# Top-k attention: the third mask tile moved to POOL, chunks and exponentials one place later

## The chip, the cores and the metric

The kernel runs on one core of a Trainium2 chip. The metric is device time in microseconds, the median of three runs of the kernel before: 4678.31 us (4674.05 to 4680.01).

The engines are written as the profile writes them: PE (TensorE), DVE (VectorE), ACT (ScalarE), POOL (GpSimd) and SP (SyncE, which only issues transfers here). Each has an instruction stream of its own and runs it in order; they meet through semaphores.

## The reference

Two batches of 2304 tokens with 512 channels go through a block: 1x1 convolutions give q, k and v in 8 heads of 64; each row of scores keeps its 128 largest values, and the rest is masked ahead of the softmax; then an output projection, and two convolutions with batch norms. The part that is changed is this one:

```python
scores = jnp.einsum('bhnd,bhmd->bhnm', q, k) * DHEAD ** (-0.5)
kth = jax.lax.top_k(scores, TOPK)[0][..., -1:]
masked = jnp.where(scores >= kth, scores, jnp.finfo(scores.dtype).min)
attn = jax.nn.softmax(masked, axis=-1)
o = jnp.einsum('bhnm,bhmd->bhnd', attn, v)
```

## The kernel before

The program is a chain of stages: projections, a guess of each row's threshold, attention (`attend`), output projection, and the two convolutions. Only `attend` is touched.

**Units and windows.** Attention works on 96 units. A unit is 384 query rows of one head, as three tiles of 128 rows by 2304 keys. Each engine runs the same sequence of windows, numbered k, and in window k works on several units at once: the scores of unit k+1 are made and kept, the thresholds of units k and k+1 are searched, the largest marked values of unit k-1 are picked out, and unit k-2 is masked, exponentiated and multiplied with the values. Nothing schedules this: the order on each engine is the order in which its `window(k)` is written, and a wait at one instruction holds back all that stands behind it on that engine.

**What one window holds, by engine.**

- PE: `score` makes half a tile of scores in `ps_s` (six matmuls, six halves a window; there is one set of three banks, so half n+1 waits until DVE has kept half n). `turned_scores(u, p)` makes chunk p of a unit's scores again, with keys on the partitions, adds the row shift, and adds the mask with matmuls against a unit matrix; there are nine chunks, in two banks `ps_t`. `weighted(u, p)` multiplies an exponentiated chunk with the values. `turn_maxima` turns the row maxima; `tally` sums over rows the flags that say whether each row's threshold was found.
- ACT: nine passes over a tile that mark and count the scores above a threshold (`count_tile`), nine exponentials of a chunk (`exp_pair`), one mask of a tile (`mask_last`, a steep ReLU in bf16), `make_shift` (copies the turned maxima beside the queries) and `move_out`.
- DVE: six `keep_half` (scores from PSUM to SBUF, with their maxima), three `lower` (adds marks and scores into `low`, so that only the marked ones stay), twelve maxima over segments (`largest`), `merge`, `judge`, then `take_verdict` (reads what `tally` gave), `settle` (repairs rows whose threshold wasn't found, which is rare) and two masks of a tile in fp8 (L1091).
- POOL: `start_search`, two rounds of `move_threshold` and `place_ranks`, all on 128 x 3 to 128 x 48 elements.

**Names used below.** `settled` is the semaphore that DVE raises when a unit's thresholds are final (L1106); the masks follow it. `make_shift` of unit k-1 ends with `shift_made`, and `score(k+2, 0)` waits for it (L737). `tally(k-1)` (L789) is waited for by `take_verdict(k-1)` at the head of DVE's next window (L1073), ahead of `keep_half`, `largest(0)`, `settle` and the masks.

Of the kernel before, what the change touches and what calls it, by code (L numbers as in the profile page):

```python
# [440 lines left out]
SLOTS = RING * UNIT  # L441
# [14 lines left out]
NEAR_TILES = UNIT - 1  # L456
# [3 lines left out]
def attend(nc, t, first_t, span):  # L460
# [12 lines left out]
    with ctx:  # L473
# [9 lines left out]
        marks = sb("marks", [P, SLOTS, N], FP8)  # L483
        steep_marks = sb("steep_marks", [P, 2, N], BF16)
        low = sb("low", [P, N])
# [59 lines left out]
        masked = stream("masked", RING * NEAR_TILES)  # L545
        settled = stream("settled")
        last_masked = stream("last_masked", RING)
# [35 lines left out]
        def kept_scores(u, j):  # L583
            return scores[j][:, u % KEPT_RINGS[j]]

# [72 lines left out]
        def _(pool):  # L658
# [10 lines left out]
            def start_search(u, turn):  # L669
                a = u % RING  # L670
                cols = bass.ds(u * UNIT if turn is None else turn * (CYCLE * UNIT) + u * UNIT, UNIT)
                pool.wait_ge(masked.sem, upto(masked, u - RING, NEAR_TILES, NEAR_TILES - 1, turn))
# [10 lines left out]
            def move_threshold(u, r, turn):  # L683
# [4 lines left out]
                nc.gpsimd.tensor_tensor(now[:, a, :, 0], ends[:, a, :, 0, 0], workplaces[0][3][:], ALU.subtract).then_inc(placed[r + 1].sem, 1)  # L688

# [33 lines left out]
        def _(pe):  # L723
# [21 lines left out]
            def turned_scores(u, p, turn):  # L745
# [11 lines left out]
                if p == 0:  # L757
                    pe.wait_ge(masked.sem, upto(masked, u, NEAR_TILES, NEAR_TILES - 1, turn))
                    pe.wait_ge(last_masked.sem, upto(last_masked, u, 1, 0, turn))
                    wait_apart(pe)  # L760
                for c in range(2):
                    for j in range(NEAR_TILES):
                        nc.tensor.matmul(bank[:, c, j * P:(j + 1) * P], marks[:, u % RING * UNIT + j, chunks[c]], unit8[:], start=False, stop=False)  # L763
                    last = nc.tensor.matmul(bank[:, c, NEAR_TILES * P:UQ], steep_marks[:, u % 2, chunks[c]], minus_unit[:], start=False, stop=True)  # L764
# [26 lines left out]
            def window(k, turn):  # L791
                def both(p):
                    if there(k - 2, turn):
                        weighted(k - 2, p, turn)
                        if p + 2 < CHUNK_PAIRS:
                            turned_scores(k - 2, p + 2, turn)
# [876 lines left out]
```

## Time and profile before

| | |
|---|---|
| median of three runs | 4678.31 us |
| the profiled execution's own time | 4679.59 us |
| its span in the trace | 4677.9 us |
| granted TensorE clock, mean | 0.958 |
| PE busy | 4113.5 us (88%) |
| DVE busy | 3626.9 us (78%) |
| ACT busy | 3196.6 us (68%) |
| POOL busy | 1274.1 us (27%) |

The shares are over the whole program. Attention lies between about 450 and 3610 us of the span, and the shares of one window there are in the section of rows. A row of a timeline gives the start in us from the span's start, the duration, the engine, the line in the kernel, the operation, what it writes and reads, and in brackets how long its engine stood idle ahead of it and for whom. Rows of equal form that follow each other are merged, and their number stands behind the x.

### The profile page before, as it was taken

To read this page: it belongs to the slowest core of one execution; us is meant where nothing else is said; L and a number is where in the kernel's file an instruction comes from. 1 tells how busy PE (TensorE), PEld (TensorE's weight loads), DVE (VectorE), ACT (ScalarE), POOL (GpSimd) and SP (SyncE) were. 2 spreads that over 40 slices of the span, in tenths; PEclk is the share of its full clock that TensorE was granted. 3 is DMA by queue.
4 is the path that set the end of the run, shared out by engine and by line. 5 is a ranking of instruction groups with operands and counts; after the bars stand their busy time and mean duration, and the time that the engine had idled before them with its cause. 6 is when DMAs were issued, how large, how long until landed. Compare 5 with 4: busy or idle time off the path is not lost. (4 is left out here: it accounts for less than half of the span.)

```text
span 4677.9 us, 78727 instructions
## 1 busy us (share of the span) xinstructions
PE 4113.5 (88%) x22836; PEld 3144.6 (67%) x22836; DVE 3626.9 (78%) x6897; ACT 3196.6 (68%) x3382; POOL 1274.1 (27%) x3450
## 2 busy tenths in 40 slices
PE   8997699999979999999777999997999679998996
PEld 7884566666656666666555666665665568887996
DVE  5555799999989999999898999998997443335455
ACT  1221799999979999999677999997997234440002
POOL 0000344434433444343333343442442210000000
PEclk9997699999989999999889999998999889998998
DMA  5442112102112020211101012110110752325334
GB/s 175 158 146 65 43 29 48 46 27 48 33 36 48 25 49 25 49 45 29 41 22 43 26 45 49 28 47 22 45 29 12 200 145 110 112 108 178 94 94 175
DMA packets 253461, 321.54 MB, mean 69 GB/s; under 512 B 105936, under 2 KB 237360, under 8 KB 247792
## 3 DMA queue, kind: packets, MB, share of 16 engines
q1 hardware_dynamic: 241168, 286.83, 21.7%
q0 software_dynamic: 4832, 19.40, 1.3%
q10 hardware_dynamic: 6912, 9.44, 0.6%
q8 instruction: 167, 2.74, 0.2%
q14 instruction: 382, 3.13, 0.2%
HBM read 202.04 MB, written 113.54 MB: 67 GB/s over the span
## 5 line engine op out<-in xcount | busy, mean ns | idle before, releaser
L843 ACT ACTIVATE marks<-scores,now 128x2304 fp8e5<-128x2304 f32 x864 | 1909.6, 2210 | 157.0 <-DVE scores L912 136.1
L774 PE MATMUL ps_o<-probs,vals 128*65 128x384 f32 x3456 | 1263.1, 488 | 8.0 <-ACT probs L850 7.9
L740 PE MATMUL ps_s<-keys,q_rows 128*128 128x384 f32 x3456 | 797.3, 367 | 215.5 <-ACT q_cols L861 105.9
L912 DVE TENSOR_SCALAR_CACHE_REDUCE scores<-ps_s 128x1152 f32<-128x1152 f32 x576 | 776.8, 1349 | 93.8 <-PE ps_s L740 93.5
L740 PEld LDWEIGHTS ps_s<-keys,q_rows 128*128 128x128 f32 x3456 | 605.9, 195 | 333.0 <-ACT q_cols L861 147.8
L753 PE MATMUL ps_t<-q_cols,keys 128*128 128x384 f32 x1728 | 787.1, 456 | 14.7 <-issue 14.7
L940 DVE MAX8 segment_top<-low 128x8 f32<-128x576 f32 x1152 | 787.5, 745 | 3.0 <-issue 2.6
L933 DVE SCALAR_TENSOR_TENSOR low<-marks,scores 128x2304 f32<-128x2304 fp8e5 x288 | 735.7, 2554 | 22.7 <-issue 20.5
L850 ACT ACTIVATE probs<-ps_t 128x768 f32<-128x768 f32 x864 | 690.3, 799 | 30.1 <-PE ps_t L764 27.7
L774 PEld LDWEIGHTS ps_o<-probs,vals 128*65 128x65 f32 x3456 | 435.3, 137 | 350.2 <-issue 322.5
L756 PE MATMUL ps_t<-q_cols,keys_one 66*128 66x384 f32 x1728 | 589.1, 341 | 0.0
L763 PE MATMUL ps_t<-unit,marks 128*128 128x128 fp8e5 x3456 | 394.0, 223 | 155.3 <-DVE marks L1091 155.3
L595 POOL TENSOR_SCALAR now<-count 128x3 f32<-128x3 f32 x192 | 40.7, 212 | 1618.5 <-ACT marks L843 1618.5
L763 PEld LDWEIGHTS ps_t<-unit,marks 128*128 128x128 fp8e5 x3456 | 234.6, 98 | 307.2 <-issue 307.2
L753 PEld LDWEIGHTS ps_t<-q_cols,keys 128*128 128x128 f32 x1728 | 331.4, 192 | 142.5 <-issue 141.4
L756 PEld LDWEIGHTS ps_t<-q_cols,keys_one 66*128 66x128 f32 x1728 | 330.6, 191 | 88.6
L764 PE MATMUL ps_t<-minus_unit,steep_marks 128*128 128x128 bf16 x1728 | 336.5, 220 | 0.0
L856 ACT ACTIVATE steep_marks<-scores,steep_kth 128x2304 bf16<-128x2304 f32 x96 | 213.0, 2218 | 171.6 <-DVE steep_kth L1106 171.6
L1568 ACT ACTIVATE y<-ebank,bias 128x384 f32 x48 | 24.0, 582 | 395.6 <-PE ebank L1556 395.6
L1425 DVE BATCH_NORM_STATS2 stats<-h 128x6 f32<-128x512 f32 x144 | 96.9, 691 | 252.8 <-ACT h L1400 252.1
L1556 PE MATMUL ebank<-h_hi,w_hi 128*128 128x384 f32 x768 | 258.2, 336 | 22.0 <-DVE h_lo L1594 19.7
L1091 DVE TENSOR_SCALAR marks<-scores,kth 128x2304 fp8e5<-128x2304 f32 x192 | 262.7, 1409 | 0.0
(243 smaller groups left out, 6665.2 us busy)
## 6 DMA issues: line engine op xcount, KB each, us to landing
scratch_h<-h SPq DMA_DIRECT2D x16, 2304.0 KB, 7.6
h_raw<-scratch_h SPq DMA_DIRECT2D x192, 192.0 KB, 2.4
q_rows<-scratch_q_hi SPq DMA_DIRECT2D x192, 96.0 KB, 2.4
q_rows<-scratch_q_lo SPq DMA_DIRECT2D x192, 96.0 KB, 2.5
q_cols<-scratch_q_hi SPq DMA_DIRECT2D x192, 96.0 KB, 2.4
x_raw<-in_x POOLq DMA_DIRECT2D x12, 768.0 KB, 5.5
scratch_q_hi<-part_hi SPq DMA_DIRECT2D x48, 192.0 KB, 1.9
scratch_q_lo<-part_lo SPq DMA_DIRECT2D x48, 192.0 KB, 1.9
```

The lines of the kernel that those rows point to most:

```text
L740: last = nc.tensor.matmul(ps_s[:, c, 0:UQ], q_rows[:, u % 2, part, j * P:(j + 1) * P], keys[:, u // UNITS_PER_HEAD % 2, (h * 3 + c) * UQ:( ...
L753: nc.tensor.matmul(bank[:, c, 0:UQ], keys[:, head, chunks[c]], q_cols[:, u % 2, 0], start=True, stop=False)
L756: nc.tensor.matmul(bank[:, c, 0:UQ], keys_one[:, head, chunks[c]], q_cols[0:D + 2, u % 2, 1], start=False, stop=False)
L763: nc.tensor.matmul(bank[:, c, j * P:(j + 1) * P], marks[:, u % RING * UNIT + j, chunks[c]], unit8[:], start=False, stop=False)
L764: last = nc.tensor.matmul(bank[:, c, NEAR_TILES * P:UQ], steep_marks[:, u % 2, chunks[c]], minus_unit[:], start=False, stop=True)
L774: last = nc.tensor.matmul(ps_o[0:D + 1, 0:UQ], vals[:, head, 2 * p + c], probs[:, (u * CHUNK_PAIRS + p) % 2, c], start=p == 0 and c == 0, ...
L843: nc.scalar.activation(marks[:, u % RING * UNIT + j], kept_scores(u, j), ACT.Sign, bias=now[:, u % RING, j, 0:1], scale=-1.0, accum_out=co ...
L850: nc.scalar.activation(probs[:, n], ps_t[n][:, :, 0:UQ], ACT.Exp, scale=1.0 / RANGE).then_inc(exped.sem, 1)
L912: nc.vector.tensor_scalar(kept_scores(u, j)[:, h * (N // 2):(h + 1) * (N // 2)].rearrange("p (c x) -> p c x", c=3), ps_s[:, :, 0:UQ], 1.0, ...
L933: nc.vector.scalar_tensor_tensor(low[:], marks[:, u % RING * UNIT + j], 0.0, kept_scores(u, j), ALU.min, ALU.add).then_inc(own.sem, own.one())
L940: last = nc.vector.max(segment_top[:, j, s], low[:, s * SEGMENT:(s + 1) * SEGMENT])
L1091: nc.vector.tensor_scalar(marks[:, u % RING * UNIT + j], kept_scores(u, j), kth[:, u % 2, j:j + 1], MASKED, ALU.is_lt, ALU.mult, saturate= ...
```

## The change

DVE masks one tile of three instead of two (tile 0, in fp8), ACT masks tile 1 in place of tile 2, and POOL masks tile 2 into a new bf16 buffer. POOL's mask stands in window k behind `start_search(k+1)` and ahead of `move_threshold(k, 1)`; it waits for `settled` and for the last chunk of the unit before. PE's first chunk of a unit now waits for three masks of three engines.

On PE, chunks and weighted sums stand one place later: a window opens with `score(k+1, 2)` and then chunk 0, the last weighted sum of a unit falls into the window after, and `weighted` and `turned_scores` alternate in another order. On ACT, the exponentials stand one count later. The marks of tiles 1 and 2 are kept for three units instead of four.

```diff
+            def mask_on_pool(u, turn):
+                pool.wait_ge(settled.sem, upto(settled, u, 1, 0, turn))
+                pool.wait_ge(turned.sem, upto(turned, u - 1, CHUNK_PAIRS, CHUNK_PAIRS - 1, turn))
+                wait_apart(pool)
+                nc.gpsimd.tensor_scalar(pool_marks[:], kept_scores(u, POOL_TILE), kth[:, u % 2, POOL_TILE:POOL_TILE + 1], -MASKED,
+                                        ALU.is_lt, ALU.mult).then_inc(pool_masked.sem, 1)
...
                 if there(k + 1, turn):
                     start_search(k + 1, turn)
+                if there(k - 2, turn):
+                    mask_on_pool(k - 2, turn)
                 if there(k, turn):
                     move_threshold(k, 1, turn)
...
-                    pe.wait_ge(masked.sem, upto(masked, u, NEAR_TILES, NEAR_TILES - 1, turn))
-                    pe.wait_ge(last_masked.sem, upto(last_masked, u, 1, 0, turn))
+                    pe.wait_ge(masked.sem, upto(masked, u, 1, 0, turn))
+                    pe.wait_ge(steep_masked.sem, upto(steep_masked, u, 1, 0, turn))
+                    pe.wait_ge(pool_masked.sem, upto(pool_masked, u, 1, 0, turn))
...
-                if there(k - 2, turn):
-                    turned_scores(k - 2, 0, turn)
                 score_if(k + 1, 2)
-                if there(k - 2, turn):
-                    turned_scores(k - 2, 1, turn)
-                both(0)
+                turned_if(0)
+                weighted_if(k - 3, 8)
+                turned_if(1)
                 score_if(k + 1, 3)
-                both(1)
+                weighted_if(k - 2, 0)
+                turned_if(2)
                 score_if(k + 1, 4)
-                both(2)
+                weighted_if(k - 2, 1)
+                turned_if(3)
                 score_if(k + 1, 5)
-                both(3)
-                both(4)
+                weighted_if(k - 2, 2)
+                turned_if(4)
+                weighted_if(k - 2, 3)
+                turned_if(5)
                 turn_maxima(k - 1, turn)
-                if there(k - 2, turn):
-                    weighted(k - 2, 5, turn)
                 score_if(k + 2, 0)
-                if there(k - 2, turn):
-                    turned_scores(k - 2, 7, turn)
+                weighted_if(k - 2, 4)
+                turned_if(6)
                 if there(k - 1, turn):
                     tally(k - 1, turn)
-                both(6)
-                both(7)
+                weighted_if(k - 2, 5)
+                turned_if(7)
                 score_if(k + 2, 1)
-                both(8)
+                weighted_if(k - 2, 6)
+                turned_if(8)
+                weighted_if(k - 2, 7)
...
-                    if i == 0:
-                        if there(k - 3, turn):
-                            exp_pair(k - 3, CHUNK_PAIRS - 1, turn)
-                        if there(k - 2, turn):
-                            mask_last(k - 2, turn)
-                        if there(k - 3, turn):
-                            move_out(k - 3, turn)
+                    if i < 2 and there(k - 3, turn):
+                        exp_pair(k - 3, CHUNK_PAIRS - 2 + i, turn)
+                    if i == 0 and there(k - 2, turn):
+                        mask_last(k - 2, turn)
+                    if i == 2 and there(k - 3, turn):
+                        move_out(k - 3, turn)
                     if i == 7 and there(k - 1, turn):
                         make_shift(k - 1, turn)
-                    if i and there(k - 2, turn):
-                        exp_pair(k - 2, i - 1, turn)
+                    if i > 1 and there(k - 2, turn):
+                        exp_pair(k - 2, i - 2, turn)
...
-                    for j in range(NEAR_TILES):
-                        mask(k - 2, j, turn)
+                    mask(k - 2, 0, turn)
```

On PE, between the turned maxima and the tally of a window, this stood before. `round_unit,neg_max` are the maxima, `keys,q_rows` is `score(k+2, 0)`, `ps_t` a chunk, `ps_o` a weighted sum, `verdict,one_each` the tally:

```order
L783 MATMUL ps_s<-round_unit,neg_max 2x128 x3
L774 MATMUL ps_o<-probs,vals 65x384 x2
L740 MATMUL ps_s<-keys,q_rows 128x384 x6
L753 MATMUL ps_t<-q_cols,keys 128x384
L756 MATMUL ps_t<-q_cols,keys_one 128x384
...
L763 MATMUL ps_t<-unit,marks 128x128 x2
L764 MATMUL ps_t<-minus_unit,steep_marks 128x128
...
L789 MATMUL ps_s<-verdict,one_each 1x3
```

One weighted sum stood ahead of the score, and one chunk between the score and the tally. In the changed kernel the same place reads so:

```order
L799 MATMUL ps_s<-round_unit,neg_max 2x128 x3
L755 MATMUL ps_s<-keys,q_rows 128x384 x6
L790 MATMUL ps_o<-probs,vals 65x384 x2
L768 MATMUL ps_t<-q_cols,keys 128x384
L771 MATMUL ps_t<-q_cols,keys_one 128x384
...
L778 MATMUL ps_t<-unit,kept_marks 128x128
L779 MATMUL ps_t<-minus_unit,steep_marks 128x128
L780 MATMUL ps_t<-minus_unit,pool_marks 128x128
...
L805 MATMUL ps_s<-verdict,one_each 1x3
```

The weighted sum has gone from ahead of the score to between the score and the tally; the chunk still stands there.

On DVE, behind `settle`, this stood before (`steep_kth` raises `settled`; `marks<-scores,kth` is a mask, `scores,half_max` a `keep_half`, `low` a `lower`):

```order
L1106 TENSOR_SCALAR steep_kth<-kth 128x1
L1091 TENSOR_SCALAR marks<-scores,kth 128x2304 x2
L912 TENSOR_SCALAR scores,half_max<-ps_s 128x1152
L933 SCALAR_TENSOR_TENSOR low<-marks,scores 128x2304
L912 TENSOR_SCALAR scores,half_max<-ps_s 128x1152
```

and this stands there now:

```order
L1122 TENSOR_SCALAR steep_kth<-kth 128x1
L1107 TENSOR_SCALAR kept_marks<-scores,kth 128x2304
L929 TENSOR_SCALAR scores,half_max<-ps_s 128x1152
L950 SCALAR_TENSOR_TENSOR low<-search_marks,scores 128x2304
L929 TENSOR_SCALAR scores,half_max<-ps_s 128x1152
```

One of the two masks has gone. On POOL, between `start_search` and `move_threshold`, the changed kernel has the mask; before, `now<-first_t` was followed by `now<-count`:

```order
L684 COPY now<-first_t 128x3
L700 TENSOR_SCALAR pool_marks<-scores,kth 128x2304
L601 TENSOR_SCALAR now<-count 128x3
L603 TENSOR_TENSOR to_point<-now,ends 128x12
```

POOL's largest instruction in attention had 48 elements a row, this one has 2304.

## Rows read from the trace of the kernel before

**Rows 1.** One window: length, busy PE, PEld, DVE, ACT, POOL, clock, DMA share.
```profile
2026.20:2057.10 30.90, 28.84 (x169) 20.26 (x168) 29.39 (x56) 29.48 (x30) 12.57 (x35) 1.00 0.10 28
```

**Rows 2.** DVE's waits from 1400 to 1700 us: sum, times, longest.
```profile
DVE scores L912 <- PE ps_s L740: 4.7, 10, 0.5
```

**Rows 3.** DVE's timeline over one window.
```profile
2013.40 0.08 DVE L912 DVE_READ_ACCUMULATOR scores<-ps_s 128x1 f32 x1
...
2019.20 2.56 DVE L933 SCALAR_TENSOR_TENSOR low<-marks,scores 128x2304 f32<-128x2304 fp8e5 x1
2021.88 0.15 DVE L1074 CAST all_verdict<-ps_s 1x3 int32<-1x3 f32 x1
...
2026.03 0.13 DVE L1106 TENSOR_SCALAR steep_kth<-kth 128x1 f32<-128x1 f32 x1
2026.08 1.41 DVE L1091 TENSOR_SCALAR marks<-scores,kth 128x2304 fp8e5<-128x2304 f32 x1
2027.41 1.42 DVE L1091 TENSOR_SCALAR marks<-scores,kth 128x2304 fp8e5<-128x2304 f32 x1
...
2030.01 2.55 DVE L933 SCALAR_TENSOR_TENSOR low<-marks,scores 128x2304 f32<-128x2304 fp8e5 x1
...
2044.25 0.08 DVE L912 DVE_READ_ACCUMULATOR scores<-ps_s 128x1 f32 x1
```

**Rows 4.** The verdict's reads in the groups of instructions: busy, mean ns, idle before.
```profile
L1074 DVE CAST all_verdict<-ps_s 1x3 int32<-1x3 f32 x96 | 14.0, 146 | 16.2 <-PE ps_s L789 11.1
```

**Rows 5.** ACT's timeline over the same window.
```profile
2013.58 2.22 ACT L843 ACTIVATE marks<-scores,now 128x2304 fp8e5<-128x2304 f32 x1 [0.67 <-DVE scores L912]
...
2026.28 2.22 ACT L856 ACTIVATE steep_marks<-scores,steep_kth 128x2304 bf16<-128x2304 f32 x1 [0.36 <-DVE steep_kth L1106]
...
2037.85 2.22 ACT L843 ACTIVATE marks<-scores,now 128x2304 fp8e5<-128x2304 f32 x1 [0.29 <-DVE scores L912]
...
2044.43 2.22 ACT L843 ACTIVATE marks<-scores,now 128x2304 fp8e5<-128x2304 f32 x1 [0.68 <-DVE scores L912]
```

**Rows 6.** PE's timeline: score, chunk and tally, and a weighted sum with its chunk.
```profile
2019.34 1.32 PE L740 MATMUL ps_s<-keys,q_rows 128*128 128x384 f32 x6 [1.08 <-ACT q_cols L861]
2020.50 0.34 PE L753 MATMUL ps_t<-q_cols,keys 128*128 128x384 f32 x1
...
2021.66 0.19 PE L789 MATMUL ps_s<-verdict,one_each 128*1 128x3 f32 x2
...
2035.84 1.45 PE L774 MATMUL ps_o<-probs,vals 128*65 128x384 f32 x4
2036.84 0.63 PE L753 MATMUL ps_t<-q_cols,keys 128*128 128x384 f32 x1
...
2038.16 1.30 PE L740 MATMUL ps_s<-keys,q_rows 128*128 128x384 f32 x6
```

**Rows 7.** POOL's timeline in the same window.
```profile
2019.42 2.39 POOL L610 TENSOR_TENSOR part<-part,width 128x3 f32<-128x3 f32 x1
...
2025.31 0.19 POOL L678 COPY now<-first_t 128x3 f32 x1
```

**Rows 8.** POOL and DVE side by side in the output projection (timeline).
```profile
3655.01 1.32 POOL L1219 TENSOR_TENSOR o_raw<-o_raw,one_over 128x384 f32<-128x384 f32 x1
3655.65 1.09 DVE L1281 TENSOR_TENSOR o_lo<-o_raw,o_hi 128x384 fp32r<-128x384 f32 x1 [0.18 <-ACT o_hi L1246]
...
3658.20 0.56 DVE L1281 TENSOR_TENSOR o_lo<-o_raw,o_hi 128x384 fp32r<-128x384 f32 x1 [0.17 <-ACT o_hi L1246]
```

**Rows 9.** POOL's lines by size: duration in ns, least/median/most.
```profile
L661 POOL TENSOR_SCALAR_AFFINE_SELECT unit<-unit x1: 295/295/295, 434.4 to 434.4; 128x128 f32<-128x128 f32 x1
L360 POOL TENSOR_SCALAR_AFFINE_SELECT unit<-unit x1: 204/204/204, 385.8 to 385.8; 32x32 f32<-32x32 f32 x1
L1219 POOL TENSOR_TENSOR o_raw<-o_raw,one_over x48: 993/1306/1363, 3653.1 to 3800.3; 128x384 f32<-128x384 f32 x48
L688 POOL TENSOR_TENSOR now<-ends,part x192: 194/198/2437, 478.4 to 3573.0; 128x3 f32<-128x3 f32 x192
```

More of the change, by code:

```diff
@@ L440 @@
 RING = 4
-SLOTS = RING * UNIT
+SEARCH_RING = 3
 KEPT_RINGS = (4, 3, 3)
@@ L455 @@
 STEEP = 2.0 ** 80
-NEAR_TILES = UNIT - 1
+STEEP_TILE, POOL_TILE = 1, 2
 CHUNK_PAIRS = TILES // 2
@@ L544, in attend @@
         agreed = stream("agreed")
-        masked = stream("masked", RING * NEAR_TILES)
+        masked = stream("masked", RING)
         settled = stream("settled")
-        last_masked = stream("last_masked", RING)
+        steep_masked = stream("steep_masked", RING)
+        pool_masked = stream("pool_masked", RING)
         turned = stream("turned", RING * CHUNK_PAIRS)
@@ L671, in start_search @@
                 cols = bass.ds(u * UNIT if turn is None else turn * (CYCLE * UNIT) + u * UNIT, UNIT)
-                pool.wait_ge(masked.sem, upto(masked, u - RING, NEAR_TILES, NEAR_TILES - 1, turn))
+                pool.wait_ge(masked.sem, upto(masked, u - RING, 1, 0, turn))
                 wait_apart(pool)
@@ L791, in window, with turned_if, weighted_if @@
             def window(k, turn):
-                def both(p):
+                def turned_if(p):
                     if there(k - 2, turn):
-                        weighted(k - 2, p, turn)
-                        if p + 2 < CHUNK_PAIRS:
-                            turned_scores(k - 2, p + 2, turn)
+                        turned_scores(k - 2, p, turn)
+                def weighted_if(u, p):
+                    if there(u, turn):
+                        weighted(u, p, turn)
                 def score_if(u, half):
@@ L842, in count_tile @@
                     wait_apart(act)
-                nc.scalar.activation(marks[:, u % RING * UNIT + j], kept_scores(u, j), ACT.Sign, bias=now[:, u % RING, j, 0:1], scale=-1.0,
+                nc.scalar.activation(marks_of(u, j), kept_scores(u, j), ACT.Sign, bias=now[:, u % RING, j, 0:1], scale=-1.0,
                                      accum_out=count[:, u % RING, j:j + 1], saturate=False).then_inc(counted[r].sem, 1)
@@ L855, in mask_last @@
                 wait_apart(act)
-                nc.scalar.activation(steep_marks[:, u % 2], kept_scores(u, NEAR_TILES), ACT.Relu,
-                                     bias=steep_kth[:, u % 2:u % 2 + 1], scale=-STEEP).then_inc(last_masked.sem, 1)
+                nc.scalar.activation(steep_marks[:, u % 2], kept_scores(u, STEEP_TILE), ACT.Relu,
+                                     bias=steep_kth[:, u % 2:u % 2 + 1], scale=-STEEP).then_inc(steep_masked.sem, 1)
             def make_shift(u, turn):
@@ L890, in _ @@
             own = Own(own_dve)
-            for st in (kept, shift_made, masked, last_masked, out_moved):
+            for st in (kept, shift_made, masked, steep_masked, pool_masked, out_moved):
                 dve.sem_inc(st.sem, st.open)
@@ L906, in keep_half @@
                 if h == 0:
-                    if j < NEAR_TILES:
-                        dve.wait_ge(masked.sem, upto(masked, u - KEPT_RINGS[j], NEAR_TILES, j, turn))
-                    else:
-                        dve.wait_ge(last_masked.sem, upto(last_masked, u - KEPT_RINGS[j], 1, 0, turn))
+                    done = pool_masked if j == POOL_TILE else steep_masked if j == STEEP_TILE else masked
+                    dve.wait_ge(done.sem, upto(done, u - KEPT_RINGS[j], 1, 0, turn))
                 dve.wait_ge(scored.sem, upto(scored, u, 2 * UNIT, half, turn))
@@ L932, in lower @@
                 wait_apart(dve)
-                nc.vector.scalar_tensor_tensor(low[:], marks[:, u % RING * UNIT + j], 0.0, kept_scores(u, j), ALU.min, ALU.add).then_inc(own.sem, own.one())
+                nc.vector.scalar_tensor_tensor(low[:], marks_of(u, j), 0.0, kept_scores(u, j), ALU.min, ALU.add).then_inc(own.sem, own.one())
                 took["low"] = own.n
@@ L1105, in window @@
                     settle(k - 2, turn)
-                    nc.vector.tensor_scalar(steep_kth[:, k % 2:k % 2 + 1], kth[:, k % 2, NEAR_TILES:UNIT], STEEP, None, ALU.mult).then_inc(settled.sem, 1)
-                    for j in range(NEAR_TILES):
-                        mask(k - 2, j, turn)
+                    nc.vector.tensor_scalar(steep_kth[:, k % 2:k % 2 + 1], kth[:, k % 2, STEEP_TILE:STEEP_TILE + 1], STEEP, None, ALU.mult).then_inc(settled.sem, 1)
+                    mask(k - 2, 0, turn)
                 if new:
```

18 lines of the change are left out of this document (11 added, 7 removed).

## The prediction

> **What bounds the kernel now.** I read the busy times of one window of attention first. Of 30.90 us PE is busy 28.84, ACT 29.48, DVE 29.39, POOL 12.57, at full granted clock [rows 1]: three engines are nearly full, so shares don't name the bound. The waits do. DVE, over 300 us, waits only for score halves, 4.7 us in 10 waits of at most 0.5 [rows 2], and that is a loop of its own (it frees the banks that PE refills). ACT waits three times in a window, always for DVE: 0.36 us for `settled`, 0.29 and 0.67 for kept scores [rows 5]. So DVE's own sequence sets the window.
>
> The reader should then look for what is tied with it. In DVE's timeline the verdict is read at 2021.88, right behind `lower`, which ends at 2019.20 + 2.56 = 2021.76 [rows 3]; PE's tally, whose result is read there, started at 2021.66 [rows 6]. Over the program the verdict's reads waited 11.1 us for PE in 96 units [rows 4]. So a second path reaches the same instruction with no slack: end of the last kept half, ACT's count (it starts at 2013.58, after a wait for just that half) and `make_shift`, PE's `score(k+2, 0)`, one chunk, tally. Both take 2021.88 - 2013.48 = 8.40 us. From the verdict to the end of the next last half DVE takes 2044.33 - 2021.88 = 22.45 [rows 3]. A window is 8.40 + 22.45 = 30.85 us.
>
> **The change, part by part.**
>
> *DVE loses a mask.* Two masks start 1.33 us apart [rows 3], so a mask in DVE's line costs 1.33: -1.33 a window.
>
> *PE puts a weighted sum between score and tally.* Before, the tally is one chunk behind the score: 2021.66 - 2020.50 = 1.16 us. Now a weighted sum (2036.84 - 2035.84 = 1.00) stands between, and a chunk behind a weighted sum takes 2038.16 - 2036.84 = 1.32 [rows 6]. The tally falls 1.00 + 1.32 - 1.16 = 1.16 us later behind the same start: the score still waits for `make_shift`, whose place behind ACT's eighth count is unchanged. The weighted sum came out of a place where it cost nothing, in front of that score, where PE stood idle 1.08 us all the same [rows 6]. Behind the verdict on DVE stand `keep_half`, `largest`, `settle`, the masks, and by `settled` ACT's and POOL's masks. No slack is there, so the verdict is 1.16 us later: +1.16, and at least 1.0 if the 0.12 us between `lower`'s end and the read is room. A smaller DVE load does not shorten this path.
>
> *POOL gets the mask.* No row shows POOL on 2304 elements. From below: its two selects with a compare take 295 ns at 128 elements and 204 at 32, so 0.95 ns an element, and 0.295 + 2176 x 0.00095 = 2.36 us. From above: the two-input product takes 993 ns at 384, 194 at 3, so 2.10 ns an element and 0.993 + 1920 x 0.0021 = 5.02 us [rows 9]. I take 2.36, since the select reads one tensor and compares, as the mask does, and keep 5.02.
>
> POOL is idle from about 2025.5 [rows 7] and waits for `settled`. The same semaphore stands just ahead of DVE's own mask. Rows show what meets there: a three-element POOL instruction that started under `lower` took 2.39 us, to 2021.81, 0.05 behind `lower`'s end [rows 3, 7]; with 0.19 us of its own [rows 9] its work began 0.14 ahead of that end. The other way round, a DVE `o_lo` that takes 0.56 alone took 1.09 beside a POOL product that ran to 3656.33; it ended 0.41 behind that [rows 8], so 0.15 of it was already done while waiting. One engine's instruction holds the other's until it has finished.
>
> DVE's mask comes first (2026.08, before `settled` can reach POOL) and ends at 2027.49, so POOL starts working at 2027.35 and ends at 2027.35 + 2.36 = 2029.71. The `keep_half` between reads PSUM and leaves the gap in which POOL gets in. Then `lower(k-1, 1)` is due at 2030.01 - 1.33 = 2028.68 and is held 2029.71 - 2028.68 - 0.15 = 0.88 us: +0.88. Bounds: if DVE's mask, with one tensor input, does not hold POOL, POOL starts at about 2026.3, as ACT's mask does [rows 5], is done at 2028.66, and holds nothing (0); with 5.02 us for the mask it is 3.54.
>
> The Trainium skill, in SBUF — State Buffer, section "Who interferes with whom", says that VectorE and GpSimd share a port pair as an exclusive lock, taken for the whole instruction by whichever starts first, for VectorE instructions in a two-port mode or with two SBUF inputs. The rows of `lower` and `o_lo` agree for two inputs; for a mask in a two-port mode no run here shows it, and by the rule it is 0.88, without it 0.
>
> *What costs nothing.* ACT's sum is unchanged; of its chain from its mask to the count that waits for the last half, five counts, five exponentials, mask and move are the same in number. POOL's next search waits for the second count behind ACT's mask, three passes of 2.22 us behind 2026.28 [rows 5], so for 2032.9, and POOL is done with its mask at 2029.71. ACT's first exponential of the unit, which needs PE's first chunk and by it all three masks, stands behind that same count; PE needs about 1.5 us of the 3.2 between.
>
> **Sum.** 30.85 - 1.33 + 1.16 + 0.88 = 31.56 us a window, +0.71. Windows 2 to 94 hold all the units at work, 93 of them: +66 us. The profiled execution took 4679.6, so 4746; the median of the runs lies 1.3 below it: **4744 us**.
>
> **Rivals.**
>
> *POOL's mask is short, or nothing holds it.* Then DVE's loop is 30.68, and another loop binds: ACT from its mask to the count of the last half, 2044.43 - 0.68 - 0.29 - 2026.28 = 17.18 us without its waits; from that count to the verdict 8.30; verdict to mask 4.40 [rows 3, 5]: 29.88, and 1.16 for the tally, 31.04. +0.19 x 93 = +18: 4696 us. It decides when POOL takes under 1.84 us or starts with `settled`. For it: a mask with one tensor input is no `lower`. Against: the masks run at 1.41 us for 2304 elements, `lower` at 2.56, so the mask uses more of something.
>
> *POOL's mask is slow.* With 5.02 us the hold is 3.54: 34.22 a window, +3.37 x 93 = +313, 4991 us; halfway, 3.7 us, the hold is 2.22, +2.05 x 93 = +191, 4869 us. For it: a compare and a product follow each other in one instruction, and only two tiny rows give the low slope.
>
> The Trainium skill, GPSIMD Engine Reference, section "Performance pitfalls for Q7 kernels", gives 2.03 cycles an element for a compare and select that isn't unrolled, and 1.03 unrolled. At the 1.2 GHz of its specifications my estimate from these is 3.9 or 2.0 us for 2304 elements; the select's slope in the rows is nearer to the lower one. By 3.9 the hold is 2.42 and the time 4678.3 + 2.25 x 93 = 4888 us, by 2.0 it is 0.52 and 4711.
>
> *The gain comes through.* One mechanism: the tally still reaches DVE before `lower` ends, and POOL's mask lies in a gap of DVE's two-input instructions. Then ACT's loop without the tally's delay is the longest, 29.88: -0.97 x 93 = -90, 4588 us. It is decided at the tally: a delay above 1.16 us less what the window before has to spare kills it, and rows 4 say nothing is to spare.
>
> **How the numbers follow.** Forecast 0.42 (POOL's mask 1.9 to 2.8 us: hold 0.42 to 1.32, so 4702 to 4785); short or free mask 0.17; slow mask 0.27; gain 0.09; between the last two loops, within 0.2% of before, 0.05. A measurement of this kernel can tell about 0.2% (9 us) from no change. So faster 0.09, within 0.2% 0.05, slower 0.42 + 0.17 + 0.27 = 0.86. The range 4676 to 4905 leaves out the gain and most of "no change" below, and the upper third of the slow mask above.
>
> **What would show it.** In the profile after: the verdict's read waits about a microsecond for PE's tally in each window; the masked tile's instruction on POOL, from the end of DVE's mask, 2 to 3 us of work; the second `lower` longer than 2.55 us by the hold, the other two not; ACT idle longer at the count of the last half; windows of about 31.6 us. I would be wrong in the first step if the verdict waits for nothing, in the second if `lower` keeps its 2.55 us, and in the size if POOL's mask takes far more than 2.4 us.

## The result, and the profile after

The changed kernel takes 5501.0 us (median of four runs, 5495.2 to 5502.5), against 4679.2 for the kernel before: a ratio of 1.175, 95% interval 1.174 to 1.177. It is slower by 822 us, 8.8 us for each of the 93 full windows. The prediction had the sign right and the size wrong: it said 4744 us (+66), and its range ended at 4905. Nearly all the loss, 807 of the 822 us, lies between the first and the last read of the verdict, so in attention: they lie 3078.2 us apart before (526.1 to 3604.3) and 3884.9 after (527.0 to 4411.9).

One window of after, in the columns of [rows 1]. It is 39.88 us long where it was 30.90; ACT has the same work (29.55), and no engine is full any more:

```profile
2003.22:2043.10 39.88, 32.03 (x169) 22.04 (x168) 34.80 (x55) 29.55 (x31) 19.92 (x36) 0.89 0.37 80
```

DVE's 34.80 us of "busy" hold a stall, as the costliest groups of the page show (line, engine, operation, count, busy, mean ns, idle before):

```profile
L950 DVE SCALAR_TENSOR_TENSOR low<-search_marks,scores 128x2304 f32<-128x2304 fp8e5 x192 | 1085.8, 5655 | 0.2
L700 POOL TENSOR_SCALAR pool_marks<-scores,kth 128x2304 bf16<-128x2304 f32 x96 | 783.6, 8162 | 538.6 <-PE ps_t L780 410.2
```

POOL's mask takes 8.16 us in the mean, not 2.36, and ahead of it POOL sat idle 410 us for PE's last chunk. `lower`, 2.55 us before [rows 3], has a mean of 5.66 on this row, which holds two of a window's three. The timelines of one window show both. POOL, two masks in a row:

```profile
1991.42 8.07 POOL L700 TENSOR_SCALAR pool_marks<-scores,kth 128x2304 bf16<-128x2304 f32 x1 [3.49 <-PE ps_t L780]
2031.28 8.09 POOL L700 TENSOR_SCALAR pool_marks<-scores,kth 128x2304 bf16<-128x2304 f32 x1 [5.43 <-PE ps_t L780]
```

DVE around the verdict, the answer to [rows 3]:

```profile
2019.91 2.56 DVE L950 SCALAR_TENSOR_TENSOR low<-kept_marks,scores 128x2304 f32<-128x2304 fp8e5 x1
2025.18 0.15 DVE L1090 CAST all_verdict<-ps_s 1x3 int32<-1x3 f32 x1 [2.72 <-PE ps_s L805]
2029.26 0.12 DVE L1122 TENSOR_SCALAR steep_kth<-kth 128x1 f32<-128x1 f32 x1
2029.31 1.40 DVE L1107 TENSOR_SCALAR kept_marks<-scores,kth 128x2304 fp8e5<-128x2304 f32 x1
2031.91 9.20 DVE L950 SCALAR_TENSOR_TENSOR low<-search_marks,scores 128x2304 f32<-128x2304 fp8e5 x1
```

The verdict waits 2.72 us for the tally, and the second `lower` lasts 9.20 us, to 2041.11, 1.74 behind the end of POOL's mask (2031.28 + 8.09 = 2039.37). PE in the same window, and ACT's move of the finished unit:

```profile
2019.70 1.56 PE L755 MATMUL ps_s<-keys,q_rows 128*128 128x384 f32 x6 [2.38 <-ACT q_cols L881]
2024.96 0.19 PE L805 MATMUL ps_s<-verdict,one_each 128*1 128x3 f32 x2
2039.62 0.27 PE L778 MATMUL ps_t<-unit,kept_marks 128*128 128x128 fp8e5 x1 [5.46 <-POOL pool_marks L700]
```
```profile
2043.10 0.49 ACT L887 ACTIVATE out_rows<-ps_o 65x384 f32<-65x384 f32 x1 [6.29 <-PE ps_o L790]
```

Beside [rows 6], PE stands idle 2.38 us ahead of the score where it was 1.08, and the tally follows the score by 2024.96 - 2019.70 = 5.26 us where it was 2.32. The windows of 1 us show why (length, busy PE, PEld, DVE, ACT, POOL, granted clock, DMA):

```profile
2019.00:2020.00 1.00, 0.30 (x2) 0.30 (x3) 0.77 (x6) 0.95 (x4) 0.83 (x3) 1.00 0.07 22
2020.00:2021.00 1.00, 1.00 (x6) 0.96 (x5) 1.00 (x1) 1.00 (x2) 0.89 (x1) 0.81 0.00 0
2021.00:2022.00 1.00, 1.00 (x3) 0.46 (x2) 1.00 (x1) 1.00 (x1) 1.00 (x1) 0.50 0.00 0
...
2023.00:2024.00 1.00, 1.00 (x4) 0.70 (x3) 0.00 (x0) 0.00 (x0) 0.75 (x4) 0.50 0.00 0
2024.00:2025.00 1.00, 1.00 (x12) 0.73 (x10) 0.00 (x0) 0.00 (x0) 0.61 (x3) 0.99 0.00 0
```

Behind the longer idle stretch the granted clock falls to 0.50, the lower of the two levels (1.2 GHz), for about three microseconds, and the weighted sum and the chunk ahead of the tally run in it. It also falls in the wait for POOL's mask. A microsecond of PE's work behind the wait of 5.46 us above:

```profile
2040.00:2041.00 1.00, 1.00 (x6) 0.59 (x5) 1.00 (x1) 0.00 (x0) 1.00 (x1) 0.50 0.00 0
```

Behind all 25 such waits from 1400 to 2400 us PE's work runs at 0.50, for 4.6 us in the mean. The waits from 700 to 4200 us (sum, times, longest) sum up what is late:

```profile
ACT out_rows L887 <- PE ps_o L790: 535.3, 85, 8.4
PE ps_t L778 <- POOL pool_marks L700: 454.5, 85, 6.4
POOL pool_marks L700 <- PE ps_t L780: 358.3, 77, 5.5
...
DVE all_verdict L1090 <- PE ps_s L805: 181.9, 84, 3.3
```

PE waits for POOL's mask, and POOL's mask waits for PE's last chunk of the unit before: a loop that the prediction did not have.

### The profile page after: what moved, and what is told of

The parts are those of the page before. It is cut to its first block and busy times, and to the rows that moved or that the text cites. A ratio compares the mean times of both kernels' runs of the same rounds, so it can differ in the third digit from the quotient of the medians.

```text
span 5499.3 us, 78682 instructions
## 1 busy us (share of the span) xinstructions
PE 4390.9 (80%) x22836; PEld 3314.0 (60%) x22836; DVE 4099.4 (75%) x6801; ACT 3208.4 (58%) x3382; POOL 2006.4 (36%) x3546
## 3 DMA queue, kind: packets, MB, share of 16 engines
q8 instruction: 166, 2.72, 0.2%
## 5 line engine op out<-in xcount | busy, mean ns | idle before, releaser
L790 PE MATMUL ps_o<-probs,vals 128*65 128x384 f32 x3456 | 1453.0, 548 | 1.2 <-ACT probs L870 1.2
L863 ACT ACTIVATE search_marks<-scores,now 128x2304 fp8e5<-128x2304 f32 x576 | 1271.3, 2207 | 129.3 <-DVE scores L929 129.3
L950 DVE SCALAR_TENSOR_TENSOR low<-search_marks,scores 128x2304 f32<-128x2304 fp8e5 x192 | 1085.8, 5655 | 0.2
L700 POOL TENSOR_SCALAR pool_marks<-scores,kth 128x2304 bf16<-128x2304 f32 x96 | 783.6, 8162 | 538.6 <-PE ps_t L780 410.2
L768 PE MATMUL ps_t<-q_cols,keys 128*128 128x384 f32 x1728 | 899.6, 521 | 0.0
L778 PE MATMUL ps_t<-unit,kept_marks 128*128 128x128 fp8e5 x1728 | 375.6, 238 | 520.7 <-POOL pool_marks L700 520.7
L863 ACT ACTIVATE kept_marks<-scores,now 128x2304 fp8e5<-128x2304 f32 x288 | 636.0, 2208 | 43.7 <-DVE scores L929 24.1
L601 POOL TENSOR_SCALAR now<-count 128x3 f32<-128x3 f32 x192 | 175.2, 912 | 1170.9 <-ACT search_marks L863 1163.5
L778 PEld LDWEIGHTS ps_t<-unit,kept_marks 128*128 128x128 fp8e5 x1728 | 180.3, 104 | 683.4 <-issue 683.4
L780 PE MATMUL ps_t<-minus_unit,pool_marks 128*128 128x128 bf16 x1728 | 366.7, 234 | 0.0
```

What stands on the lines that cost most here:

```text
L700: nc.gpsimd.tensor_scalar(pool_marks[:], kept_scores(u, POOL_TILE), kth[:, u % 2, POOL_TILE:POOL_TILE + 1], -MASKED, ALU.is_lt, ALU.mult). ...
L768: nc.tensor.matmul(bank[:, c, 0:UQ], keys[:, head, chunks[c]], q_cols[:, u % 2, 0], start=True, stop=False)
L778: nc.tensor.matmul(bank[:, c, 0:P], kept_marks[:, u % RING, chunks[c]], unit8[:], start=False, stop=False)
L790: last = nc.tensor.matmul(ps_o[0:D + 1, 0:UQ], vals[:, head, 2 * p + c], probs[:, (u * CHUNK_PAIRS + p) % 2, c], start=p == 0 and c == 0, ...
L863: nc.scalar.activation(marks_of(u, j), kept_scores(u, j), ACT.Sign, bias=now[:, u % RING, j, 0:1], scale=-1.0, accum_out=count[:, u % RING ...
L950: nc.vector.scalar_tensor_tensor(low[:], marks_of(u, j), 0.0, kept_scores(u, j), ALU.min, ALU.add).then_inc(own.sem, own.one())
```

## The experiments

Every kernel was timed beside the kernel before, which gave 4681.5 to 4681.7 us.

**1. What costs time in POOL's mask, and what holds what.** A stage of its own behind the kernel: POOL alone in several forms, then POOL's mask beside one instruction of DVE, either one first.

```diff
+ g.tensor_scalar(dst16[:], src[:], edge[:, 0:1], 16384.0, ALU.is_lt, ALU.mult)      # and 1152, 256 columns
+ g.tensor_scalar(dst16[:], src[:], edge[:, 0:1], None, ALU.is_lt)
+ g.tensor_scalar(dst16[:], src[:], edge[:, 0:1], 2.0, ALU.subtract, ALU.mult)
+ g.tensor_copy(dst16[:], src[:])
...
+ # DVE beside POOL's mask: scalar_tensor_tensor, mask, tensor_scalar with accum_out, max
```

> The changed kernel with a stage of its own behind attention, in which POOL runs ten forms of an element-wise instruction alone, and then its mask four times behind and four times ahead of a DVE instruction on other data. Theory A (the compare is what makes POOL's mask slow): 8.0 us alone at 2304 elements, half at 1152, about 1.0 at 256; the two forms without a compare (subtract with mult, subtract with min) at 2.2 to 3 us, like the select's slope. Rival B (any two-operation tensor_scalar with a scalar read per partition costs 3.5 ns an element): all two-operation forms near 8 us and only the one-operation forms and the copy cheaper. Beside DVE: theory A and B alike expect that the mask and DVE's two-input instruction of 2.55 us hold each other until the first has finished (a two-input instruction that comes second lasts about 8 + 2.4 us); for DVE's mask in its faster form (1.41 us) the Trainium skill's rule on the shared port pair expects the same in both orders, and nothing for the accumulating form and the maximum (2.6 and about 2.5 us in both orders). Rival C: only two-input instructions are held, DVE's mask keeps 1.41 us beside POOL's.

POOL's timeline, alone (start, us), and last its mask behind an already running `lower` (L1691) and a DVE mask (L1693):

```profile
4463.35 8.04 POOL L1674 TENSOR_SCALAR p_dst<-p_src,p_edge 128x2304 bf16<-128x2304 f32 x1 [36.53 <-DVE p_tiny L1716]
...
4475.90 1.14 POOL L1676 TENSOR_SCALAR p_dst<-p_src,p_edge 128x256 bf16<-128x256 f32 x1 [0.17 <-POOL p_dst L1675]
4477.21 6.11 POOL L1677 TENSOR_SCALAR p_dst<-p_src,p_edge 128x2304 bf16<-128x2304 f32 x1 [0.17 <-POOL p_dst L1676]
4483.49 8.07 POOL L1678 TENSOR_SCALAR p_dst<-p_src,p_edge 128x2304 bf16<-128x2304 f32 x1 [0.17 <-POOL p_dst L1677]
...
4522.56 2.10 POOL L1683 CAST p_dst<-p_src 128x2304 bf16<-128x2304 f32 x1
...
4525.13 10.21 POOL L1691 TENSOR_SCALAR p_dst<-p_src,p_edge 128x2304 bf16<-128x2304 f32 x1 [0.43 <-DVE p_tiny L1719]
...
4535.82 9.07 POOL L1693 TENSOR_SCALAR p_dst<-p_src,p_edge 128x2304 bf16<-128x2304 f32 x1 [0.43 <-DVE p_tiny L1723]
```

DVE's timeline with POOL's mask first: a two-input instruction, a mask, the accumulating form that `keep_half` uses (here from SBUF), a maximum:

```profile
4562.17 9.66 DVE L1736 SCALAR_TENSOR_TENSOR p_low<-p_marks,p_src 128x2304 f32<-128x2304 fp8e5 x1 [5.99 <-POOL p_tiny L1702]
...
4572.15 9.14 DVE L1740 TENSOR_SCALAR p_dst<-p_src,p_edge 128x2304 fp8e5<-128x2304 f32 x1 [0.31 <-POOL p_tiny L1702]
...
4581.62 2.55 DVE L1744 TENSOR_SCALAR_CACHE_REDUCE p_low<-p_src 128x2304 f32<-128x2304 f32 x1 [0.33 <-POOL p_tiny L1702]
...
4589.77 2.56 DVE L1748 MAX8 p_low<-p_src 128x8 f32<-128x2304 f32 x1 [5.59 <-POOL p_tiny L1702]
```

The compare costs nothing of its own: without one (L1678) the time is the same, so Theory A fell and rival B held. A `tensor_scalar` of two operations takes (8.04 - 1.14) / 2048 = 3.37 ns an element, of one 6.11 us, a copy 2.10 us. A two-input instruction like `lower` and a mask on DVE hold POOL (10.21 and 9.07 us) and are held by it, so rival C fell; the accumulating form and the maximum do neither (POOL's mask keeps 8.04 us beside them).

**2. The order alone.** POOL's mask goes to DVE; the order of the changed kernel stays.

```diff
-                    mask_on_pool(k - 2, turn)
...
+                    nc.vector.tensor_scalar(pool_marks[:], kept_scores(k - 2, POOL_TILE), ..., -MASKED, ALU.is_lt, ALU.mult)
```

> The changed order on PE and ACT, but tile 2 masked by DVE again (bf16, into the same buffer), so POOL has no mask. Theory A (the length of POOL's mask and what it holds make the loss; the new order costs what the tally's delay costs): 30.85 + 1.16 = 32.0 us a window, about 107 us over the kernel before: 4770 to 4800 us, with the verdict's read waiting about 1.0 us for PE. Rival B (the new order itself starves PE and lowers its clock): over 5000 us.

4969.4 us, ratio 1.061 (1.060 to 1.063): +288 us with no mask on POOL at all. Neither theory held: the time lies between their ranges. DVE's timeline shows the late tally and a short wait for the last chunk:

```profile
1620.74 0.15 DVE L1088 CAST all_verdict<-ps_s 1x3 int32<-1x3 f32 x1 [2.66 <-PE ps_s L803]
1626.78 1.42 DVE L1124 TENSOR_SCALAR pool_marks<-scores,kth 128x2304 bf16<-128x2304 f32 x1 [0.52 <-PE ps_t L778]
```

**3. The same with an early tally**, directly behind the score.

```diff
                 score_if(k + 2, 0)
+                if there(k - 1, turn):
+                    tally(k - 1, turn)
                 weighted_if(k - 2, 4)
                 turned_if(6)
-                if there(k - 1, turn):
-                    tally(k - 1, turn)
```

> As the one before, and the tally moved to directly behind score(k+2, 0), ahead of the weighted sum and the chunk. Theory A: the verdict waits for nothing, DVE's own sequence binds again at 30.85 us: 4660 to 4695 us. Rival B (PE's new order costs in other places too, at ACT's seventh exponential): stays over 4740 us.

4956.1 us, ratio 1.058 (1.057 to 1.060): only 13 us better. The wait for the verdict is gone, and DVE's second mask waits instead for the last chunk (255 us in 79 times from 700 to 3700 us, from 40 in experiment 2). So all that PE does behind that score is late, not the tally alone. Theory A fell, and rival B held.

**4. The changed kernel with an early tally**, by the same edit.

> The changed kernel as it is, POOL's mask included, with only the tally moved to directly behind score(k+2, 0). Theory A (the hold and the tally's delay add up on DVE): the verdict's wait of 2.6 us a window goes, 37.3 us a window, about 5260 us. Rival B (PE, late and at the lower clock, binds by another way, ACT's exponential that waits 2.4 us among them): the wait moves to another instruction and the time stays over 5420 us.

5606.2 us, ratio 1.198 (1.196 to 1.200): slower than the change itself by 105 us, so Theory A fell and rival B held. In the window read, no `lower` is held (2.55 or 2.56 us each), and yet POOL's masks start 2036.05 - 1995.08 = 40.97 us apart, each waiting for the last chunk; PE then waits for POOL's mask, and DVE for PE's score halves (rows of POOL, PE and DVE):

```profile
2036.05 9.28 POOL L700 TENSOR_SCALAR pool_marks<-scores,kth 128x2304 bf16<-128x2304 f32 x1 [5.06 <-PE ps_t L780]
```
```profile
2004.62 0.27 PE L778 MATMUL ps_t<-unit,kept_marks 128*128 128x128 fp8e5 x1 [6.67 <-POOL pool_marks L700]
```
```profile
2010.43 1.36 DVE L929 TENSOR_SCALAR_CACHE_REDUCE scores<-ps_s 128x1152 f32<-128x1152 f32 x1 [9.13 <-PE ps_s L755]
```

Taking away one wait handed the time to the next, since the loop through POOL's mask and the nine chunks goes on. It is even 1.1 us longer than in the changed kernel, and POOL's row shows where: its mask now starts 1.34 us ahead of the end of a `lower` (2034.83 to 2037.39) and is held by it, so it takes 9.28 us where it took 8.07. Without the mask the loop is as long as in the changed kernel, 40.97 - 9.28 = 31.69 us against 39.86 - 8.07 = 31.79.

**5. The order with one weighted sum put back** (experiment 2, with chunk 4's sum ahead of the score again).

```diff
+                weighted_if(k - 2, 4)
                 score_if(k + 2, 0)
-                weighted_if(k - 2, 4)
```

> The new order with all three masks off POOL (DVE masks tiles 0 and 2), and the weighted sum of chunk 4 put back ahead of score(k+2, 0). Theory A (the moved weighted sum is the order's whole cost: without it PE stands idle 2.37 us there, its granted clock falls to 0.50, and score, chunk and tally run at half speed): PE idles about 1.1 us at the score, the clock stays at 1.00, the verdict waits for nothing, and the window is 30.9 us again: 4670 to 4710 us. Rival B (the rest of the order costs: exponentials one count later, chunk 8 late): 4850 us or more, with PE's clock at 1.00 at the score and a wait for chunk 8 at DVE's second mask.

4732.9 us, ratio 1.011 (1.009 to 1.013): 237 of the 288 us are gone by one moved call, and PE's idle time at the score is 1.09 us again at full clock. The 51 us left lie between the theories' bounds, so neither held in full; DVE's second mask still waits 40 us for the last chunk there, a wait that this stand-in for POOL's mask brings with it.

**6. A short pass in place of POOL's mask.** Waits, place and buffer are as in the changed kernel; the marks are a copy of the scores, so nothing of tile 2 is masked.

```diff
-                nc.gpsimd.tensor_scalar(pool_marks[:], kept_scores(u, POOL_TILE), kth..., -MASKED, ALU.is_lt, ALU.mult)
+                nc.gpsimd.tensor_copy(pool_marks[:], kept_scores(u, POOL_TILE))
```

> The changed kernel with POOL's mask replaced by a plain copy of the scores into the same buffer (what it computes is not the mask; its waits and its place are the same). Alone on POOL such a copy took 2.10 us, close to the 2.36 us of the prediction. Theory A (the mask's length makes 5501 us; the order costs what the run with the order alone cost): the window is that run's 33.97 us, less a DVE mask of 1.33, and up to 0.9 for a short hold: 32.6 to 33.5 us, 4845 to 4930 us. Rival B (the prediction's own sum holds once the mask is short): 30.85 - 1.33 + 1.16 + 0.62 = 31.30 us, 4720 us.

4884.7 us, ratio 1.043 (1.042 to 1.045). Theory A held, and rival B's 4720 us fell. With a pass as short as the prediction assumed, the change still loses 203 us, so the size of the mask is not the whole miss. PE's timeline, two windows of this kernel:

```profile
2018.21 1.33 PE L754 MATMUL ps_s<-keys,q_rows 128*128 128x384 f32 x6 [2.38 <-ACT q_cols L880]
...
2021.82 0.19 PE L804 MATMUL ps_s<-verdict,one_each 128*1 128x3 f32 x2
```
```profile
2050.20 1.86 PE L754 MATMUL ps_s<-keys,q_rows 128*128 128x384 f32 x6 [2.39 <-ACT q_cols L880]
...
2055.44 0.19 PE L804 MATMUL ps_s<-verdict,one_each 128*1 128x3 f32 x2
```

The idle time is the same; the lag from score to tally is 3.61 us in the first, at a clock of 1.00, and 5.24 in the second, where the clock is 0.50 from 2051 to 2054. There is nothing between: of 28 windows from 1400 to 2400 us, 8 have about 3.60 and 20 have 4.97 to 5.27. In the changed kernel it is 10 of 25 at 3.60; in the kernel before, all 30 have 2.30 to 2.32.

**7. Two buffers for POOL's marks** in the changed kernel. To make room the search's marks are kept for two units; no wait in ACT's trace is for room there.

```diff
-        pool_marks = sb("pool_marks", [P, N], BF16)
+        pool_marks = sb("pool_marks", [P, 2, N], BF16)
-                pool.wait_ge(turned.sem, upto(turned, u - 1, CHUNK_PAIRS, CHUNK_PAIRS - 1, turn))
+                pool.wait_ge(turned.sem, upto(turned, u - 2, CHUNK_PAIRS, CHUNK_PAIRS - 1, turn))
```

> The changed kernel with two buffers for POOL's marks, so that POOL's mask waits for the last chunk of two units before, which is long done (room for it: the search's marks are kept for two units). Theory A (the loop from POOL's mask over nine chunks to POOL's next mask sets the window): the loop is gone and the time falls below 5300 us. Rival B (the hold of DVE behind POOL's mask costs as much by itself: 30.85 - 1.33 + 2.6 for the late tally + about 7.2 for the hold = 39.3 us): 5400 to 5500 us.

5433.2 us, ratio 1.161 (1.159 to 1.163): 68 us less than the changed kernel. Theory A fell and rival B held: the loop through the buffer was the longest by little, and the hold is right behind it.

**8. Two buffers, and the weighted sum put back.**

> As the run with two buffers, and the weighted sum of chunk 4 put back ahead of score(k+2, 0). Theory A (two costs are left, and they add: the hold, 7.2 us, and the late tally, which is gone here): 30.85 - 1.33 + 7.2 = 36.7 us a window, 5225 us. Rival B (the late tally hides behind the hold, as DVE waits for POOL anyway): the same time as with two buffers alone, within 30 us. Rival C (POOL's mask now runs beside instructions of DVE that it does not hold): below 4900 us, with every `lower` at 2.55 us.

5240.8 us, ratio 1.120 (1.118 to 1.121). Theory A held, its 5225 us are 16 off; its rivals fell. Hold and late tally are separate costs. POOL and DVE:

```profile
2040.36 9.01 POOL L700 TENSOR_SCALAR pool_marks<-scores,kth 128x2304 bf16<-128x2304 f32 x1 [0.69 <-DVE steep_kth L1122]
```
```profile
2040.02 1.41 DVE L1107 TENSOR_SCALAR kept_marks<-scores,kth 128x2304 fp8e5<-128x2304 f32 x1
...
2042.62 8.49 DVE L950 SCALAR_TENSOR_TENSOR low<-search_marks,scores 128x2304 f32<-128x2304 fp8e5 x1
```

POOL starts under DVE's mask, is held by it to 2041.43, and then holds `lower` for 8.49 - 2.55 = 5.94 us.

**9. The short pass, and the weighted sum put back.**

> As the run with the short mask (a copy of 2.10 us in place of POOL's mask; it does not compute the mask), and the weighted sum of chunk 4 put back ahead of score(k+2, 0). Theory A (late tally and long mask are the two costs, and both are gone): 30.85 - 1.33 for DVE's mask + 1.32 for the hold that the second `lower` showed in the run with the short mask = 30.84 us a window, 4670 to 4700 us. Rival B (the rest of the order keeps the 51 us that the order cost with this weighted sum put back): 4720 us or more.

4669.7 us, ratio 0.9974 (0.9963 to 0.9985), at the lower end of Theory A's range: Theory A held and rival B fell. With both costs out, the order of the change and a pass on POOL are a little faster than before. POOL and DVE:

```profile
2019.43 2.10 POOL L700 CAST pool_marks<-scores 128x2304 bf16<-128x2304 f32 x1 [2.45 <-PE ps_t L779]
```
```profile
2020.25 3.70 DVE L949 SCALAR_TENSOR_TENSOR low<-search_marks,scores 128x2304 f32<-128x2304 fp8e5 x1
```

**10. The kernel before with the tally ahead of its chunk**, the control for the next two.

> The kernel before with one edit: the tally directly behind score(k+2, 0), ahead of the chunk. It is the control for the next two. Theory A (DVE's own sequence sets the window beside the tally's path, with 0.12 us between `lower`'s end and the verdict's read): at most 0.12 x 93 = 11 us faster, 4668 to 4682 us. Rival B (the chunk, now later by the tally, delays an exponential on ACT): 4690 us or more.

4657.3 us, ratio 0.9951 (0.9937 to 0.9964): 24 us faster, more than the 11 that Theory A allowed; rival B fell as well. Windows of 30.7 to 31.0 us became 30.5 in most cases and 30.9 in others, so the tally's path was longer than DVE's own sequence. The 0.12 us of [rows 3] did not show by how much: with the tally early the read starts 0.08 to 0.09 us ahead of `lower`'s end in 94 of 96 units, where before it started 0.10 to 0.17 behind it in 57. Summed over the units the reads are 18 us earlier against `lower`'s end, most of the 24.

**11 and 12. A part of a tile on POOL.** Before's order, the early tally, and POOL masks only the last columns of tile 0 with one operation, behind the second threshold move of one unit and ahead of the first of the next; DVE masks the rest.

```diff
+ nc.gpsimd.tensor_scalar(part_marks[:], kept_scores(u, 0)[:, CUT:N], kth[:, u % 2, 0:1], None, ALU.is_lt)   # between move_threshold(k, 1) and (k + 1, 0)
- nc.vector.tensor_scalar(marks..., kept_scores(u, j), ...)
+ nc.vector.tensor_scalar(marks_of(u, j)[:, 0:n], kept_scores(u, j)[:, 0:n], ...)     # n = CUT for tile 0
```

> The kernel before, its order kept but for the tally directly behind score(k+2, 0); POOL masks only columns 1280 to 2304 of tile 0, with a single operation (alone on POOL 6.11 us for 2304 columns, so 2.7 us for 1024), behind its second threshold move, and DVE masks the rest of tile 0 and tile 1. Theory A (the loss came from the size of POOL's piece and its place, not from POOL as such): DVE's mask is 1024/2304 x 1.28 = 0.57 us shorter, the tally has 1.16 us to spare, nothing two-input of DVE lies beside the piece for long: about 30.3 us a window, 4620 to 4650 us. Rival B (the piece meets `lower` or a mask of DVE after all and holds it 1 us or more, or PE waits for it at chunk 5): 4690 us or more.

> As the run with POOL's part of tile 0, with 768 columns on POOL in place of 1024 (chunks 6 to 8; 2.1 us of POOL). Theory A: DVE's mask 0.43 us shorter, about 30.45 us a window, 4635 to 4655 us, so some 10 us above the run with 1024 columns. Rival B (what decides is a hold): the larger the piece the longer the hold, and this run is the faster of the two by 20 us or more.

With 1024 columns 4618.7 us, ratio 0.9865 (0.9850 to 0.9881); with 768, 4621.5 us, ratio 0.9871 (0.9856 to 0.9886). The first beats both kernels. The times lie 1 and 13 us below Theory A's ranges. That the second is 3 us slower is within the intervals; it is not 20 us faster, so rival B fell in both runs, and the 10 us that Theory A put between the two did not show either, for a reason that stays open. Against the control POOL's 1024 columns bring 4657.3 - 4618.7 = 39 us, of the 0.57 x 93 = 53 that the shorter mask would give. POOL's piece and DVE's two masks (2.19 us together, 2.75 before):

```profile
2009.73 2.86 POOL L703 TENSOR_SCALAR part_marks<-scores,kth 128x1024 bf16<-128x1024 f32 x1
```
```profile
2006.44 2.54 DVE L961 SCALAR_TENSOR_TENSOR low<-far_marks,scores 128x2304 f32<-128x2304 fp8e5 x1
...
2019.19 2.56 DVE L961 SCALAR_TENSOR_TENSOR low<-near_marks,scores 128x2304 f32<-128x2304 fp8e5 x1
2025.78 2.19 DVE L1119 TENSOR_SCALAR near_marks<-scores,kth 128x1280 fp8e5<-128x1280 f32 x2
```

The piece ends at 2012.59 and lies between two `lower`, neither of which is held.

## Why the prediction was wrong

Three kernels lead from before to after, one step at a time (the step to the full mask also takes the second buffer):

| kernel | us | step |
|---|---|---|
| before | 4681.5 | |
| new order but for one weighted sum, POOL pass of 2.10 us | 4669.7 | -12 |
| POOL's mask in full (two buffers) | 5240.8 | +571 |
| the weighted sum between score and tally | 5433.2 | +192 |
| one buffer: the changed kernel | 5501.0 | +68 |

**POOL's mask: the step that failed most.** The prediction took 2.36 us, by the slope of two small selects [rows 9], and bounded it at 5.02 by the two-input product. It took 8.04 to 8.16. Both rows stood for other operations: at 3.37 ns an element a `tensor_scalar` of two operations costs more than either, and nothing in the trace of before bounded it from above. The two estimates from the Trainium skill, GPSIMD Engine Reference, section "Performance pitfalls for Q7 kernels", 3.9 and 2.0 us, fell short as well. The Trainium skill, GPSIMD Engine Reference, section "Engine selection", calls one-input work on GpSimd roughly line rate; the copy agrees (2.10 us), the `tensor_scalar` at 6.05 to 8.07 us does not, and the measurement decides.

**The hold was right in its kind.** Put 8.04 us into the prediction's own sum: 2027.35 + 8.04 - 2028.68 - 0.15 = 6.56 us, and `lower` was held 5.94 (experiment 8) to 6.65 (after). With a pass of 2.10 us starting at 2019.43, it gives 2021.53 - 2020.25 - 0.15 = 1.13; measured 3.70 - 2.55 = 1.15. The disputed half, whether a DVE mask with one tensor input holds POOL, is settled by POOL's 9.07 us behind such a mask. What the prediction quoted from the Trainium skill, SBUF — State Buffer, section "Who interferes with whom", agrees with this in both forms, 9.66 and 9.14 us. The rival "nothing holds it" is out.

**POOL's wait was misread.** The prediction let POOL wait for `settled`. The change also makes it wait for the last chunk of the unit before, and that came later: the copy in experiment 9 started 2.45 us behind an idle POOL, released by PE's chunk. With the long mask this closes a loop, mask, nine chunks, next mask: 39.86 us from mask to mask in after (1991.42 to 2031.28). The one buffer costs 68 us; 57 of them lie in the second `lower`, as a mask that starts later holds it longer (1085.8 us for the 192 `lower`s on `search_marks` in after, 1029.1 in experiment 7).

**"What costs nothing" was wrong for PE.** It gave PE 1.5 of 3.2 us of room ahead of ACT's first exponential. With the mask ending 2039.37 - 2029.38 = 9.99 us behind `settled`, PE waited 5.46 us in the window, ACT's move 6.29. The -1.33 and the hold of 6.56 together make (6.56 - 1.33) x 93 = 486 us; experiment 8 lies 559 above before. DVE's groups of experiment 9 (short pass) and 8 (full mask) show what the step of 571 us is made of:

```profile
L949 DVE SCALAR_TENSOR_TENSOR low<-search_marks,scores 128x2304 f32<-128x2304 fp8e5 x192 | 596.2, 3105 | 0.2
L928 DVE TENSOR_SCALAR_CACHE_REDUCE scores<-ps_s 128x1152 f32<-128x1152 f32 x576 | 774.1, 1344 | 98.6 <-PE ps_s L754 98.5
```
```profile
L950 DVE SCALAR_TENSOR_TENSOR low<-search_marks,scores 128x2304 f32<-128x2304 fp8e5 x192 | 1029.1, 5360 | 0.2
L929 DVE TENSOR_SCALAR_CACHE_REDUCE scores<-ps_s 128x1152 f32<-128x1152 f32 x576 | 776.3, 1348 | 223.3 <-PE ps_s L755 223.2
```

The held `lower`s are 1029.1 - 596.2 = 433 us longer, and DVE waits 223.2 - 98.5 = 125 us more for score halves: 558 of 571. The second term is a late PE. It waits for the mask 4.8 us in most windows of experiment 8, and behind all 26 such waits from 1400 to 2400 us its work runs at a granted clock of 0.50 for 4.5 us in the mean; in experiment 9 only two waits there pass a microsecond. How much of the 125 us is the wait and how much the clock no run separates.

**The late tally was right in its place, and too small.** At full clock the lag is 3.60 us, 3.60 - 2.32 = 1.28 more than before, near the 1.16 that was predicted. But the weighted sum that "cost nothing" in front of the score had been filling PE's time there: without it PE is idle 2.38 us instead of 1.08, and in 15 of the 25 windows counted in after the granted clock then falls to 0.50 and the lag is 5.25. The mean delay is (10 x 1.28 + 15 x 2.93) / 25 = 2.27 us. Moving that one sum costs 192 us with the long mask, 215 with the short one (experiments 6 and 9), and 237 without POOL (2 and 5), against 1.16 x 93 = 108 in the sum. With either pass on POOL the cost lies in the verdict's reads: over the program they wait 205.2 us for the tally in experiment 7 and 17.0 in 8, 228.5 in 6 and 15.6 in 9.

**DVE's saved mask** fits the runs: of 1.33 us a window a hold of 1.15 leaves 0.18 x 93 = 17 us, near the 12 us that experiment 9 gained. No run measured it alone. **The tie** at the start was not quite one: experiment 10 shows that the tally's path, and not DVE's own sequence, set most windows before, at 24 us in all. Of the ways in which the prediction said it could be wrong, the last came true: "POOL's mask takes far more than 2.4 us". Its slow-mask rival had the mechanism, but with 5.02 us as its end it stopped at 4991.

## What to carry to other kernels

An operation that no row shows on an engine is not bounded by other operations there, however near they look: measure it alone, at its size, before moving work to it. Check what the moved work shares with its old engine, since here VectorE stood still for most of POOL's mask; of the forms tried, only accumulating and maximum instructions of VectorE ran beside it free of charge. And an instruction in front of a wait is not worthless because the wait is there anyway: here the clock stayed up behind every wait of 1.1 us that was read, and fell behind most of those that were 2.4 us long without it.

## What the runs showed of the hardware

- One pass over 128 x 2304 on POOL alone: copy 2.10 us, `tensor_scalar` of one operation 6.05 to 6.11, of two 8.04 to 8.07, the same for the three pairs of operations tried (experiment 1). A mask on DVE takes 1.41.
- In two of four forms DVE and POOL exclude each other for a whole instruction: behind POOL's running mask DVE's two-input form took 9.66 us (2.55 alone) and its mask 9.14 (1.41 alone); the accumulating form took 2.55 and the maximum 2.56. Behind them POOL's mask took 10.21, 9.07, 8.04 and 8.04.
- An idle stretch of about 2.38 us on PE, recurring each window, was followed by a granted clock of 0.50 in some windows (15 of 25 in after, 20 of 28 in experiment 6, 24 of 24 in experiment 4) and of 1.00 in the others; one of 1.08 to 1.10 never was, in the 30 windows read of before. In the waits of 3.3 us or more for POOL's mask the clock fell each time: 25 of 25 in after, 26 of 26 in experiment 8.
